# The edge stage of a graph network: VectorE and GpSimd put in another order, and one-hot products from three bf16 parts

## The diff under test

The edge stage gets another order on VectorE, TensorE and ScalarE; GpSimd keeps its order, but `add_inner(u)` now also waits for `hot_t` of u + 2, which VectorE makes just before `weigh`. On VectorE `product` and `take_sums` now come right behind `shift`; `one_hot` and `one_hot_turned` (now with lag 0) come before `weigh`. TensorE's `gather_near` has lag 1 and comes behind `hidden`; `add_up` is split into `add_first` and `add_second`, with `hidden` and `gather_near` between them. ScalarE swaps `scale_vectors` and `scale_firsts`.

The near rows are kept as three bf16 parts whose sum is the f32 row: the first is the rounded row, the second the rounded rest, the third what is left. ScalarE makes the first part, GpSimd the others, block by block in the node stage. `hot_t` and `places` become bf16, and the products through `hot_t` (near and q) become three bf16 products each, added in PSUM. The x rows get a tile of their own (`c.own`). Some tiles move into space of `c.pair`, and `inner`, `soft` have one buffer instead of two.

```diff
-        c.local_rows = nc.dram_tensor("local_rows", [T * P], F32, kind="Internal").ap()
-        c.table = sbuf(c, "table", [P, NB, ROW], F32, stack)
+        c.local_rows = nc.dram_tensor("local_rows", [T * P], BF16, kind="Internal").ap()
+        c.own = sbuf(c, "own_rows", [P, NB, D], F32, stack)
+        c.near = sbuf(c, "near_parts", [P, NB, PARTS, X_AT], BF16, stack)
...
-        hidden = sb("hidden", [P, 2, N])
-        gate = sb("gate", [P, 2, N])
+        hidden, gate = (c.pair[:, n * 2 * NB:(n + 1) * 2 * NB, 0, :].rearrange("p (o b) i -> p o b i", o=2)
+                        for n in range(2))
+        blocked = lambda ap: ap.rearrange("p (b i) -> p b i", i=P)
...
+            chain, _, _ = chained(pool, rest_step)
+            for b in range(NB):
+                pool.wait_ge(first_part, b + 1)
+                r = rest[:, b % 2, :]
+                chain(nc.gpsimd.tensor_tensor(r, near_rows[:, b, :], c.near[:, b, 0, :], ALU.subtract))
+                chain(nc.gpsimd.tensor_copy(c.near[:, b, 1, :], r))
+                chain(nc.gpsimd.tensor_tensor(c.near[:, b, 2, :], r, c.near[:, b, 1, :], ALU.subtract))
...
-                nc.scalar.copy(c.table[:, b, 0:X_AT], ps[4 + b % 4][:, 0:X_AT]).then_inc(near_out, 1)
+                nc.scalar.copy(near_rows[:, b, :], ps[4 + b % 4][:, 0:X_AT]).then_inc(near_out, 1)
+                act.wait_ge(near_out, b + 1)
+                nc.scalar.copy(c.near[:, b, 0, :], near_rows[:, b, :]).then_inc(first_part, 1)
...
-                nc.vector.tensor_tensor(x_t[:, 1 + m, :], x_t[:, 1 + m, :], gate[:, 1, :], ALU.mult) \
+                nc.vector.tensor_tensor(blocked(x_t[:, 1 + m, :]), blocked(x_t[:, 1 + m, :]), gate[:, 1, :, :], ALU.mult) \
...
-        places = sb("places", [P, 3, SUP])
-        hot_t = sb("hot_t", [P, 3, SUP])
+        places = sb("places", [P, 3, SUP], BF16)
+        hot_t = sb("hot_t", [P, 3, SUP], BF16)
         hot = sb("hot", [P, 2, TPS, P])
-        q = sb("q", [P, 2, HID])
-        inner = sb("inner", [P, 2, TPS, MUL])
-        inner_t = sb("inner_t", [P, SUP])
-        attr_t = sb("attr_t", [TPS * HID, P])
-        soft = sb("soft", [P, 2, P])
+        q = sb("q", [P, 2, PARTS, HID], BF16)
+        inner = sb("inner", [P, TPS, MUL])
+        inner_t = c.pair[:, (NB + 8) * FB:(NB + 8) * FB + TPS, 0, :]
+        attr_t = c.pair[0:TPS * HID, (NB + 8) * FB + TPS, 0, :]
+        soft = sb("soft", [P, P])
...
-                nc.gpsimd.tensor_copy(q[:, u % 2:u % 2 + 1, :], c.table[:, bass.ds(block_of, 1), Q_AT:Q_AT + HID]) \
+                nc.gpsimd.tensor_copy(q[:, u % 2:u % 2 + 1, :, :], c.near[:, bass.ds(block_of, 1), :, Q_AT:Q_AT + HID]) \
                     .then_inc(q_ready, 1)
 
             def add_inner(u):
 
-                b, r = u % 2, u % UNROLL
+                r = u % UNROLL
                 pool.wait_ge(prod_ready, u + 1)
-                freed(pool, turned, u, 2)
-                nc.gpsimd.tensor_tensor(inner[:, b, :, :], far[:, r, :, 0:MUL], far[:, r, :, MUL:2 * MUL], ALU.add) \
+                if u + 2 < S:
+                    pool.wait_ge(hot_t_ready, u + 3)
+                freed(pool, turned, u, 1)
+                nc.gpsimd.tensor_tensor(inner[:], far[:, r, :, 0:MUL], far[:, r, :, MUL:2 * MUL], ALU.add) \
                     .then_inc(ip_ready, 1)
                 pool.wait_ge(ip_ready, u * 2 + 1)
-                nc.gpsimd.tensor_tensor(inner[:, b, :, :], inner[:, b, :, :], far[:, r, :, 2 * MUL:3 * MUL],
+                nc.gpsimd.tensor_tensor(inner[:], inner[:], far[:, r, :, 2 * MUL:3 * MUL],
                                         ALU.add).then_inc(ip_ready, 1)
...
-                    last = nc.tensor.matmul(near_ps[:, k, 0:3 * MUL], hot_t[:, u % 3, k * P:k * P + P],
-                                            c.table[:, bass.ds(block_of, 1), P1_AT:X_AT], start=True, stop=True)
+                    for n in range(PARTS):
+                        last = nc.tensor.matmul(near_ps[:, k, 0:3 * MUL], hot_t[:, u % 3, k * P:k * P + P],
+                                                c.near[:, bass.ds(block_of, 1), n, P1_AT:X_AT], start=(n == 0),
+                                                stop=(n == PARTS - 1))
...
-                nc.tensor.matmul(hid_ps[0:TPS * HID, :], c.w_f1[:], attr_t[:], start=True, stop=True)
+                nc.tensor.matmul(hid_ps[0:TPS * HID, :], c.w_f1[:], attr_t, start=True, stop=True)
                 to = [hid_ps[(TPS + k) * HID:(TPS + k + 1) * HID, :] for k in range(TPS)]
                 for k in range(TPS):
-                    nc.tensor.matmul(to[k], c.w_s1[:, 2, :], inner_t[:, k * P:k * P + P], start=True, stop=False)
-                for k in range(TPS):
-                    last = nc.tensor.matmul(to[k], q[:, u % 2, :], hot_t[:, u % 3, k * P:k * P + P], start=False,
-                                            stop=True)
+                    nc.tensor.matmul(to[k], c.w_s1[:, 2, :], inner_t[:, k, :], start=True, stop=False)
+                for n in range(PARTS):
+                    for k in range(TPS):
+                        last = nc.tensor.matmul(to[k], q[:, u % 2, n, :], hot_t[:, u % 3, k * P:k * P + P],
+                                                start=False, stop=(n == PARTS - 1))
...
-            def add_up(u):
+            def add_first(u):
                 pe.wait_ge(hot_ready, u + 1)
                 pe.wait_ge(thirds_ready, u + 1)
                 pe.wait_ge(msgs_ready, u + 1)
                 pe.wait_ge(vectors_ready, u + 1)
                 freed(pe, sums_added, u, 1)
-                of = msg[u % 2]
+                of, n = msg[u % 2], 1 + len(BY_ACT[0])
                 nc.tensor.matmul(sum_ps[:], hot[:, u % 2, 0, :], of[:, 0, 0:FB, :], start=True, stop=False)
-                for k in range(TPS):
-                    n = 1 + len(BY_ACT[k])
-                    nc.tensor.matmul(sum_ps[:, 0:n * MUL], hot[:, u % 2, k, :], of[:, k, ADDED:ADDED + n, :],
-                                     start=False, stop=False)
+                nc.tensor.matmul(sum_ps[:, 0:n * MUL], hot[:, u % 2, 0, :], of[:, 0, ADDED:ADDED + n, :], start=False,
+                                 stop=False)
+
+            def add_second(u):
+                of, n = msg[u % 2], 1 + len(BY_ACT[1])
+                nc.tensor.matmul(sum_ps[:, 0:n * MUL], hot[:, u % 2, 1, :], of[:, 1, ADDED:ADDED + n, :], start=False,
+                                 stop=False)
                 nc.tensor.matmul(sum_ps[:], hot[:, u % 2, 1, :], of[:, 1, 0:FB, :], start=False, stop=True) \
                     .then_inc(sums_ready, 1)
 
-            staged([(4, filters), (3, turn), (2, gather_near), (3, hidden), (6, add_up)])
+            staged([(4, filters), (3, turn), (6, add_first), (3, hidden), (1, gather_near), (6, add_second)])
...
-                freed(act, filtered, u, 2)
-
-                to = soft[:, u % 2, :]
+                freed(act, filtered, u, 1)
+
+                to = soft[:]
...
-            staged([(4, take_filter), (3, take_turned), (4, scale_vectors), (3, take_hidden), (5, scale_firsts)])
+            staged([(4, take_filter), (3, take_turned), (5, scale_firsts), (3, take_hidden), (4, scale_vectors)])
...
-            staged([(4, shift), (6, block_of), (7, take_sums), (5, messages), (1, one_hot_turned), (2, product),
-                    (5, one_hot), (4, weigh)])
+            staged([(4, shift), (2, product), (7, take_sums), (5, messages), (6, block_of), (5, one_hot),
+                    (0, one_hot_turned), (4, weigh)])
```

More of the change, by code:

```diff
@@ L582, in gcn_inputs @@
     c.code_i = sbuf(c, "code_i", [P, T2], I32, stack)
+    c.i_block = sbuf(c, "i_block", [P, TE], F32, stack)
     c.key_of_tile = sbuf(c, "key_of_tile", [P, T2], F32, stack)
@@ L1106 @@
 LAGS = 7
+PARTS = 3
 UNROLL = 6
@@ L1149, in interaction_nodes @@
         sb = lambda name, shape, dtype=F32: sbuf(c, name, shape, dtype, stack)
-        tile_rows = sb("tile_rows", [P, 2, P])
+        tile_rows = sb("tile_rows", [P, 2, P], BF16)
+        near_rows = sb("near_rows", [P, NB, X_AT])
+        rest = sb("near_rest", [P, 2, X_AT])
         w_pre = sb("w_pre", [P, 2, MUL])
@@ L1197, in _ @@
             sp.wait_ge(near_out, NB)
-            sp.dma_start(rows[:, :, 0:X_AT - P1_AT], c.table[:, :, P1_AT:X_AT]).then_inc(stored, 16)
+            sp.dma_start(rows[:, :, 0:X_AT - P1_AT], near_rows[:, :, P1_AT:X_AT]).then_inc(stored, 16)
             for b in range(0, NB, 2):
                 sp.wait_ge(table_ready, b + 2)
-                sp.dma_start(rows[:, b:b + 2, X_AT - P1_AT:], c.table[:, b:b + 2, X_AT:ROW]).then_inc(stored, 16)
+                sp.dma_start(rows[:, b:b + 2, X_AT - P1_AT:], c.own[:, b:b + 2, :]).then_inc(stored, 16)
             sp.wait_ge(stored, 16 * (3 + NB // 2))
@@ L1258, in _ @@
                         last = nc.tensor.matmul(ps[2 * o + half][:], w_g[:, 1, k, o * P:o * P + P],
-                                                hidden[:, k, half * D:half * D + D], start=(k == 0), stop=(k == 1))
```

(29 more changed lines are left out.)

7 lines of the change are left out of this document (3 added, 4 removed).

## The computation

```python
pd0 = p0[edge_dst]
ip1 = jnp.einsum('eum,eum->eu', p1[edge_dst], p1[edge_src]) / 3.0
s0 = jnp.concatenate([pd0, pd0, ip1], axis=-1)
...
w = ssp(edge_attr @ W_f1) @ W_f2 * (ssp(s0 @ W_s1) @ W_s2)
w1, w2, w3, w4 = jnp.split(w, 4, axis=-1)
x0e, x1e = split_irreps(x[edge_src])
out0 = w1 * x0e * sh0[:, None] + w4 * (jnp.einsum('eum,em->eu', x1e, sh1) / jnp.sqrt(3.0))
out1 = w2[:, :, None] * x0e[:, :, None] * sh1[:, None, :] + w3[:, :, None] * x1e * sh0[:, None, None]
out = jax.ops.segment_sum(merge_irreps(out0, out1), edge_dst, num_segments=old_x.shape[0])
```

## Where the time went without the edit

| | |
|---|---|
| time, median of 3 runs | 1619.62 us (1617.2 to 1623.02) |
| the profiled execution | 1620.53 us, span 1618.2 us |
| busy in the span | PE 1416.6, DVE 1203.9, ACT 767.3, POOL 705.5 us |
| granted TensorE clock, mean | 0.93 of full speed |
| node stage of the interaction | 798.77 to 870.89 |
| edge stage | 870.89 to 1464.73; all stages of the pipeline at work from 918.16 to 1440.77 |

### One profiled run, no edit

One profiled execution on the slowest core, in us unless ns is written; L12 is line 12 of the kernel. 1 busy time (PEld: TensorE's weight loads), 2 busy tenths in 40 slices (PEclk: granted clock), 3 DMA queues, 4 the chain that ended last, 5 costly groups with the idle time before them and its releaser, 6 DMA issues. The chain is left out here.

```text
span 1618.2 us, 21654 instructions
## 1 busy us (share of the span) xinstructions
PE 1416.6 (88%) x6471; PEld 830.5 (51%) x6471; DVE 1203.9 (74%) x2024; ACT 767.3 (47%) x1989; POOL 705.5 (44%) x744
## 2 busy tenths in 40 slices
PE   5599899899997769999565899999999999985998
PEld 3255577444445468999543344444444444443443
DVE  8976588523043979898454999999999999997023
ACT  2155355200001178889421676776776776761100
POOL 0000499267710664000003777777777777750000
PEclk9899999999997878889777999999999999997999
DMA  8993000000001035000114444444444444410101
GB/s 229 47 130 123 1 2 1 1 12 16 16 4 46 0 118 77 8 1 1 33 44 164 132 149 136 136 144 138 135 149 135 136 147 135 137 40 1 59 14 39
DMA packets 96960, 122.70 MB, mean 76 GB/s; under 512 B 49915, under 2 KB 78225, under 8 KB 96849
## 3 DMA queue, kind: packets, MB, share of 16 engines
q1 hardware_dynamic: 80497, 49.79, 16.8%
q0 software_dynamic: 16352, 71.55, 14.4%
HBM read 100.94 MB, written 11.59 MB: 70 GB/s over the span
## 5 line engine op out<-in xcount | busy, mean ns | idle before, releaser
L1412 POOL DMA_INDIRECT far<-far_rows,far_node x150 | 166.8, 1112 | 106.7 <-DVE far_node L1571 72.7
L432 POOL TENSOR_SCALAR hot_i<-iota_row,il 128x128 f32<-128x128 bf16 x125 | 108.2, 884 | 180.3 <-DVE il L454 172.1
L613 POOL DMA_INDIRECT records<-recs,place_i x136 | 136.6, 1004 | 87.5 <-issue 40.8
L1541 ACT ACTIVATE pair<-f_ps,recs 128x256 f32<-128x256 f32 x150 | 72.2, 481 | 164.5 <-PE s_ps L1488 164.5
L1041 PE MATMUL sum_ps<-wx,prob_t 128*128 128x65 f32 x1024 | 137.9, 294 | 12.5 <-DVE prob_t L1073 12.5
L1041 PEld LDWEIGHTS sum_ps<-wx,prob_t 128*128 128x128 f32 x1024 | 135.7, 213 | 14.2 <-DVE prob_t L1073 14.1
L1552 ACT ACTIVATE far<-far,recs 128x128 f32<-128x128 f32 x450 | 140.9, 408 | 0.0
L1454 PE MATMUL near_ps<-table,hot_t 128*128 x300 | 120.8, 526 | 9.4 <-DVE hot_t L1581 9.3
L708 PE MATMUL gcn_ps<-pair,hs 128*128 128x512 f32 x256 | 113.1, 604 | 3.2 <-DVE hs L771 3.2
L367 PE MATMUL perm_ps<-hot_high,hot_low 128*128 128x400 f32 x272 | 96.6, 518 | 20.2 <-ACT hot_high L237 20.2
L1488 PE MATMUL f_ps<-w,soft 32*128 32x512 f32 x300 | 84.5, 640 | 29.8 <-DVE soft L1603 29.8
(11 more groups left out here) (324 smaller groups left out, 3297.6 us busy)
## 6 DMA issues: line engine op xcount, KB each, us to landing
places<-local_rows SPq DMA_DIRECT2D x75, 128.0 KB, 4.3
pair<-zeros SPq DMA_DIRECT2D x1, 8576.0 KB, 59.6
s_all<-s_rows SPq DMA_DIRECT2D x8, 512.0 KB, 7.8
records<-empty_record SPq DMA_DIRECT2D x1, 2925.0 KB, 72.6
far<-far_rows,far_node POOLq DMA_INDIRECT x150, 4.9
recs<-in_edge_attr SPq DMA_DIRECT2D x1, 2176.0 KB, 26.9
records<-recs,place_i POOLq DMA_INDIRECT x136, 2.2
w_gcn<-in_L_gnn_W_gcn SPq DMA_DIRECT2D x2, 1024.0 KB, 7.8
```

The source lines that it names most:

```text
L432: nc.gpsimd.tensor_scalar(hot_i[:, g % 2, k, 1, :], c.iota_row[:], il[:, t + k:t + k + 1], None, ALU.is_equal).then_inc(hot_i_ready, 1)
L613: c.nc.gpsimd.indirect_dma_start(c.rows[:, :], bass.IndirectOffsetOnAxis(ap=c.place_i[:, t:t + 1], axis=0), c.recs[:, t, :], None).then_in ...
L1412: nc.gpsimd.indirect_dma_start(far[:, u % UNROLL, k, :], None, c.far[:, :], bass.IndirectOffsetOnAxis(ap=far_node[:, t:t + 1], axis=0)) \
```

## A guess before measuring

VectorE bounds the edge stage's 7.57 us turn, TensorE nearly as full at 7.18; after the change TensorE sets 6.90. 69 turns save 46, the node stage costs 4: 1620.5 - 46 + 4 = 1578.5, median-adjusted to 1577, range 1550 to 1606.

## Timing with the edit

The kernel now needs 3.9% less time.

The changed kernel takes 1554.61 us (median of 4 runs, 1551.67 to 1559.29), the kernel before beside it 1618.41 us (4 runs, 1616.45 to 1623.02): a ratio of 0.9605, with an interval of 0.9569 to 0.964. The forecast was 1577 in a range of 1550 to 1606. The profiled execution took 1552.31 us, its span is 1550.4 us.

What follows compares the result with a forecast made beforehand.

Steps and rivals of the forecast that it cites:

- rival e: Edge stage: GpSimd blocks VectorE's PSUM passes too; turn 9.3 us, 119 us lost, about 1743; chance 0.02.
- rival d: Edge stage: TensorE's granted clock falls to 0.88; turn 7.84 us, 1642 us in all; chance 0.06.
- rival (c): Edge stage: TensorE falls below the loop through GpSimd, which binds at 6.54; 71 us saved, 1553; chance 0.10.
- I take 1.06: TensorE's near: six bf16 records of 384 columns, between 0.96 and 1.26 us, priced at 1.06, saving 0.43 a turn.
- the bf16 row: Profile row on TensorE: two bf16 records of 512 columns 0.43 us from the next group, one cycle a column.
- two cycles a column and 0.05 more: TensorE's f32 record cost: 512 columns 0.475 us apart, so four near records of 384 columns give 1.48.
- Fill and drain of the pipeline keep their lags: 0: Edge stage's start and end: no time gained or lost, with ends of 5 us either way.
- The node stage, +4: Node stage: 3.2 us for three gate products each waiting for one GpSimd instruction, 0.8 for the tensor_scalars before.
- VectorE waiting at take_sums: Sign in the edge stage's turn: VectorE waits there, with TensorE back to back and a turn near 6.9 us.
- Rival (a): TensorE in the edge stage: six near products cost 0.22 each, turn 7.25; 22 us saved, 4 lost, 1602; chance 0.19.
- Rival (b): GpSimd's queue in the edge stage: stretched gathers make it 7.02 a turn; 38 us saved, 4 lost, 1586; chance 0.09.
- the ring: Edge-stage loop: hot_t, GpSimd's inner adds, thirds, L1628, rest of messages, one-hots, hot_t; summed to 6.54 us a turn.

Runs made afterwards that it cites:

- the order alone: Changed kernel's new order, but near rows, q, hot_t and places stay f32 (no bf16 parts): 1586.14 us, ratio 0.9813 to the kernel before.
- two-parts kernel: Changed kernel with the third bf16 part of the near rows left out, in node stage and products: 1540.52 us, ratio 0.9539 to the kernel before.
- the kernel with four products: Changed kernel with the near product of the third bf16 part done twice: 1578.79 us, ratio 0.9756 to the kernel before.
- one part: Changed kernel with only the first bf16 part of the near rows, second and third left out: 1535.92 us, ratio 0.9494 to the kernel before.
- The kernel with late casts: Changed kernel with ScalarE's eight casts to the first part moved behind all eight near copies in the node stage: 1554.36 us, one run.

## Looking back

### Why the prediction was right, and where its sizes were off

The side, the bound and the place were right: a turn set by TensorE back to back, L1650 still 0.55 behind thirds and harmless, the one-hots unblocked, weigh and the other PSUM passes not blocked at all (rival e), no clock loss in the edge stage (rival d: from 915 to 1375 us the granted clock is 1.00). The forecast was 42 us, the profiled executions differ by 68. The forecast's own range was 1560 to 1595, and 1554.61 lies below it; the wider range holds it because it reaches down to rival (c). Four terms make up the 26:

- TensorE's part: the saving of 0.43 at near was 0.51 (six records at 0.163, not 0.18); the q products, priced at +0.08, saved 0.05; the split of add_up, priced at +0.05, costs 0.09 in the sums. 7.18 - 0.51 - 0.05 + 0.09 = 6.71, measured 6.72, instead of 6.88, which the sum took as 6.90: 12.4 us over 69 turns. The step that failed here is "I take 1.06": the bf16 row alone would have given 0.97. It rests on "two cycles a column and 0.05 more", and that 0.05 isn't a cost of each record: L1525's two records lie 0.43 apart and filters 0.52 behind the second, so about 0.09 falls on the border of the group, and near has no such border in its new place. Of the 0.51, 0.10 is this border, saved by the order (1.49 to 1.39 in the order alone), and 0.41 is bf16.
- "Fill and drain of the pipeline keep their lags: 0": the lags stayed, but 74 turns lie between the first and the last filters, not the 69 of the steady part, and all became shorter. With the fill 6.0 us.
- The node stage, +4, was -1.7: 5.7 us. The gate products were stretched to 5.04, not to 6.7: they alternated with GpSimd, as the step said, but two of the three paid 0.77 and the first nothing, not each a whole GpSimd instruction of 1.07. The two-parts kernel, whose GpSimd is done by then, has them at 3.50, so the +1.5 is GpSimd's. Against it stand 2.3 us by which they start earlier (52.34 us behind the stage's start, before 54.68) and 0.9 behind them. The 2.3 us are luck of the profiled execution: TensorE's products ahead of them ran at a granted clock of 1.00, before at 0.81, and in the kernel with four products, whose node stage is the same, they start at 54.84 and the stage takes 73.28 (last section).
- Other stages: 1.4 us.

"VectorE waiting at take_sums" didn't show: in the changed kernel its spare time is taken up by L1650, and it shows no idle time; with the order alone, at a turn of 7.18, take_sums does wait a little (it starts 1.00 behind product, 0.86 in the changed kernel). Rival (a) had near at 1.42 or more: it was 0.98. Rival (b), gathers stretched by one-hots, is out: the second gather is 0.96, as in the earlier trace rows, where only `hot_t` lay beside it. By the rule of the Trainium skill that the prediction weighed there ("SBUF — State Buffer", "Who interferes with whom") it would have been longer; the trace doesn't show that. Rival (c), the ring at 6.54, is what two parts reach; the changed kernel stops 0.17 short of it. That its time came within 2 us of that rival's 1553 is luck: the fill, the node stage and the other stages gave what the turn didn't.

### What to carry to other kernels

Where two engines are nearly as full, compute each one's own turn without waits, and every ring through the others, before a change: here 7.18 for TensorE said what the order alone would bring (31 us of the 64), and 6.54 for the ring said where less TensorE work stops paying (two parts 14 us more, one part hardly more than that). An engine without idle time isn't the bound if one of its instructions is long only because it stands still beside another engine: look for a row that takes longer than its elements need and see whether it shrinks without moving the end. An added wait can be worth 22 us if it holds one engine's instruction back until the other engine's short ones are through.

### What was unexpected of the hardware

0.27 us on GpSimd decide over 0.9 us on VectorE (one-hots 0.48 or 1.38): when one engine's instruction follows on the other's, not the amount of work.

TensorE's clock in the node stage differs from run to run over the same instructions. The changed kernel, the one without the added wait and the one with four products have the same node stage; their edits touch the edge stage alone. Busy time by stretch, 37 to 45 and 45 to 53 us behind the stage's start, in this order (columns: microseconds, busy time of PE, PEld, DVE, ACT, POOL, granted clock, DMA):

```profile
835.32:843.32 8.00, 8.00 (x41) 7.72 (x42) 7.21 (x5) 6.35 (x14) 7.27 (x9) 0.60 0.01 2
843.32:851.32 8.00, 6.50 (x16) 2.57 (x14) 0.66 (x1) 3.35 (x6) 7.33 (x10) 1.00 0.54 197
```

```profile
837.47:845.47 8.00, 4.89 (x35) 4.02 (x34) 6.48 (x5) 5.96 (x13) 7.33 (x10) 1.00 0.19 70
845.47:853.47 8.00, 5.77 (x14) 2.28 (x12) 1.40 (x2) 2.75 (x4) 7.41 (x9) 1.00 0.36 129
```

```profile
833.63:841.63 8.00, 4.89 (x37) 4.25 (x36) 6.89 (x5) 6.33 (x14) 7.40 (x9) 0.87 0.14 51
841.63:849.63 8.00, 8.00 (x15) 3.36 (x14) 0.00 (x0) 2.05 (x3) 7.34 (x9) 0.70 0.41 148
```

TensorE's products for the gates start about 44 us behind the stage's start, again in this order:

```profile
842.69 7.13 PE L1270 MATMUL node_ps<-pair,w_g 128*128 128x512 f32 x16
844.11 7.13 PE L1270 MATMUL node_ps<-pair,w_g 128*128 128x512 f32 x16 [3.11 <-DVE pair L1353]
840.68 9.96 PE L1270 MATMUL node_ps<-pair,w_g 128*128 128x512 f32 x16 [3.11 <-DVE pair L1353]
```

In the first, TensorE runs at 0.60 of full speed in a stretch in which it is busy throughout, the products one after the other at the lower level (1.2 GHz) for most of it, and then at 1.00. In the second it has 1.00 in both, in spite of a wait of 3.11 us ahead of these products. In the third the same wait stands ahead of the same products, the clock of the second stretch is 0.70, and they take 2.83 us longer. The kernel with late casts looks like the second, with 1.00 in both stretches and the same wait. So neither the instructions nor the wait decide the clock here. VectorE's gate products follow 52.34, 51.60 and 54.84 us behind the stage's start; the kernel before, with 54.68, lies in this spread. What decides the clock stays open.
